# Two transformer layers on one core: shared expert with stationary weights, bias by VectorE, rows fetched across a round's end

### Which function is being tuned?

```python
x = x + _L1_xattn_ref(_layernorm(x), ctx, ...)     # ends with: return ctx @ Wo + bo
x = x + _L1_ffn_ref(_layernorm(x), ...)

def _L1_ffn_ref(hidden_states, gate_w, shared_gate_w, w13, w2, se_gate_up_w, se_down_w):
    gu = x @ se_gate_up_w.T                        # I_sh = 704
    shared = silu(gu[:, :I_sh]) * gu[:, I_sh:] @ se_down_w.T
    shared = shared * sigmoid(x @ shared_gate_w.T)
    weights, sel = top_k(softmax(x @ gate_w.T), 4)
    cw = zeros((M, E)).at[arange(M)[:, None], sel].add(weights)
    for e in range(60):
        gu_e = x @ w13[e].T
        h = silu(gu_e[:, :176]) * gu_e[:, 176:]
        acc = acc + cw[:, e, None] * (h @ w2[e].T)
    return shared + acc
```

### Which lines change?

1. The shared expert is one layer of width 704. The weights are the stationary operand and 512 tokens the moving one, so the hidden layer comes out transposed: 12 units (2 halves of the tokens, 6 chunks of 128 hidden columns, the last of 64), and no transposes between. The routing's turns on TensorE are after unit 0 and in units 3 to 7; the gathers of the first 8 blocks are issued in units 9 to 11.
2. The bias of both output projections is broadcast to 128 partitions and added to `xs` by VectorE, one tile ahead of the projection. The semaphores of the stage before are cleared late in the attention's program on VectorE instead of at its start.
3. In `routed_l1` gathers and their transposes run past a round's end; only the very end waits for everything.
4. The stores of the second split of the queries are issued by SyncE, not by ScalarE.

```diff
         normalised = weighted if SH == 1 else sem("normalised")
-        ow, ob = m.k_tm[:, 0:KD, :], m.k_tm[0:1, KD, :]
+        ow, ob = m.k_tm[:, 0:KD, :], m.k_tm[:, KD, :]
...
                     pe.wait_ge(ow_ld, 16)
-                    pe.wait_ge(ob_ld, 16)
                 pe.wait_ge(at_ready, i + 1)
                 if 0 < i < NT - 1:
                     pe.wait_ge(out_used, i)
-                matmul_tile(nc, ps[:, out_bank(i) + 1, 0:D], m.xT, i, ow, ob, m.ones_row[:]).then_inc(out_ps, 1)
+                matmul_tile(nc, ps[:, out_bank(i) + 1, 0:D], m.xT, i, ow).then_inc(out_ps, 1)
             for n in range(AHEAD * UP):
...
         @block.vector
         def _(dve):
-            m.clear_sems(dve)
             chain = Chain(dve, step)
...
+            def biased(i):
+                if i == 0:
+                    dve.wait_ge(ob_ld, 16)
+                chain.link(nc.vector.tensor_tensor(m.xs[:, i, :], m.xs[:, i, :], ob, ALU.add))
...
                     added(n - OUT - 1)
+                if 0 <= n - OUT < NT - 2:
+                    biased(n - OUT)
+            for i in (NT - 2, NT - 1):
+                biased(i)
+            m.clear_sems(dve)
             for i in (NT - 2, NT - 1):
                 added(i)
...
         written(0)
+        written(1)
         for a in range(2):
             sp.wait_ge(part_dma[a], 2 * 16 * WRITES)
         for u in range(UNIT_BUFS[lay.name]):
...
         square(5)
         mid(1)
         copied(7)
-        act.wait_ge(lo_ready, 2)
-        split_writes(act, m, m.stacks[lay.name], Q_SPLITS[1], part_dma)
         square(6)
         square(7)
...
 ROWS = TOP1 * T
-MASK_STEP, TABLE_STEP = 7, 15
+HALVES, TILES = 2, NT // 2
+UNITS = HALVES * CH
+MASK_UNIT, TABLE_UNIT = 0, 3
+HBUF, YSH = 3, 3
 XBUF, YBUF, FETCH = 11, 4, 8
+FETCH_UNIT, FETCH_AT = UNITS - 3, (0, 2, 5, FETCH)
...
         @block.tensor
         def _(pe):
-            def gate_up(k):
-                i, e = k // SH1, k % SH1
-                if i == 0:
-                    pe.wait_ge(sw_loaded[e], 32)
-                if k >= 2:
-                    pe.wait_ge(silu_done, k - 1)
-                for c in range(KD):
-                    ins = nc.tensor.matmul(ps[:, k % 2, 0:2 * I1], m.xT[:, c, i * P:(i + 1) * P], sw13[:, e, c, :],
-                                           start=(c == 0), stop=(c == KD - 1))
+            def gate_up(q):
+                h, c = q // CH, q % CH
+                if h == 0:
+                    pe.wait_ge(sw_loaded[c], 16)
+                if q >= 2:
+                    pe.wait_ge(silu_done, q - 1)
+                for a in range(2 if c < CH - 1 else 1):
+                    own = slice((2 * c + a) * P, (2 * c + a + 1) * P)
+                    for k in range(KD):
+                        ins = nc.tensor.matmul(ps[:, 2 * (q % 2) + a, :], sw13[:, k, own],
+                                               m.xT[:, k, h * TILES * P:(h + 1) * TILES * P],
+                                               start=(k == 0), stop=(k == KD - 1))
                 ins.then_inc(gu_ps, 1)
-            def turn_hid(k):
-                pe.wait_ge(hid_done, k + 1)
-                if k >= 2:
-                    pe.wait_ge(ht_done, k - 1)
-                for c in range(2):
-                    ins = nc.tensor.transpose(ps[0:HC, 2 + k % 2, c * P:(c + 1) * P],
-                                              hid[:, k % 2, c * HC:(c + 1) * HC], m.ident[:])
-                ins.then_inc(ht_ps, 1)
-
-            def outputs(k):
-                i, e = k // SH1, k % SH1
-                pe.wait_ge(ht_done, k + 1)
-                if e == 0 and i >= 2:
-                    pe.wait_ge(y_copied, i - 1)
-                for c in range(2):
-                    ins = nc.tensor.matmul(ps[:, 4 + i % 2, 0:D], hidT[:, k % 2, c * P:(c + 1) * P], sw2[:, e, c, :],
-                                           start=(e == 0 and c == 0), stop=(e == SH1 - 1 and c == 1))
-                ins.then_inc(y_ps, 1)
+            def outputs(q):
+                h, c = q // CH, q % CH
+                rows = P if c < CH - 1 else LAST
+                pe.wait_ge(hid_done, q + 1)
+                if q == 0:
+                    pe.wait_ge(sw2_loaded, 32)
+                for t in range(TILES):
+                    if c == 0 and h > 0:
+                        pe.wait_ge(y_copied, (h - 1) * TILES + t // 2 * 2 + 2)
+                    if c == 0 and t % 2 == 0:
+                        nc.tensor.matmul(ps[:, 4 + t // 2, :], zeros_bf[:, 0:P], zeros_bf[:], start=True, stop=False)
+                    nc.tensor.matmul(ps[:, 4 + t // 2, (t % 2) * D:(t % 2 + 1) * D],
+                                     hid[0:rows, q % HBUF, t * P:(t + 1) * P], sw2[0:rows, c, :],
+                                     start=False, stop=(c == CH - 1 and t % 2 == 1)).then_inc(y_ps, 1)
...
             gate_up(1)
-            turn_hid(0)
-            for k in range(STEPS):
-                if k + 2 < STEPS:
-                    gate_up(k + 2)
-                if k + 1 < STEPS:
-                    turn_hid(k + 1)
-                outputs(k)
-                if k == MASK_STEP:
+            for q in range(UNITS):
+                if q + 2 < UNITS:
+                    gate_up(q + 2)
+                if TABLE_UNIT < q <= TABLE_UNIT + NT // 2:
+                    table(2 * (q - TABLE_UNIT) - 1)
+                outputs(q)
+                if q == MASK_UNIT:
                     ranks()
-                if TABLE_STEP <= k < TABLE_STEP + NT:
-                    table(k - TABLE_STEP)
+                if TABLE_UNIT <= q < TABLE_UNIT + NT // 2:
+                    table(2 * (q - TABLE_UNIT))
...
+            def silu(q):
+                b, last = 2 * (q % 2), q % CH == CH - 1
+                rows, up = (slice(0, LAST), ps[LAST:2 * LAST, b, :]) if last else (slice(0, P), ps[:, b + 1, :])
+                act.wait_ge(gu_ps, q + 1)
+                if q >= 2:
+                    act.wait_ge(hid_done, q - 1)
+                if q >= HBUF:
+                    act.wait_ge(y_ps, TILES * (q - HBUF + 1))
+                nc.scalar.activation(hid[rows, q % HBUF, :], ps[rows, b, :], ACT.Silu)
+                nc.scalar.copy(lin[rows, q % 2, :], up).then_inc(silu_done, 1)
...
         @block.gpsimd
         def _(pool):
-            def multiply(k):
-                pool.wait_ge(silu_done, k + 1)
-                if k >= 2:
-                    pool.wait_ge(ht_ps, k - 1)
-                nc.gpsimd.tensor_tensor(hid[:, k % 2, :], act_g[:, k % 2, :], lin[:, k % 2, :], ALU.mult
+            def multiply(q):
+                rows = slice(0, P if q % CH < CH - 1 else LAST)
+                pool.wait_ge(silu_done, q + 1)
+                nc.gpsimd.tensor_tensor(hid[rows, q % HBUF, :], hid[rows, q % HBUF, :], lin[rows, q % 2, :], ALU.mult
                                         ).then_inc(hid_done, 1)
             def add_tile(i):
                 pool.wait_ge(y_copied, i + 1)
-                nc.gpsimd.tensor_tensor(m.xs[:, i, :], m.xs[:, i, :], ysh[:, i % 2, :], ALU.add).then_inc(added, 1)
+                nc.gpsimd.tensor_tensor(m.xs[:, i, :], m.xs[:, i, :], ysh[:, i % YSH, :], ALU.add).then_inc(added, 1)
             nc.gpsimd.memset(zero_row, 0.0).then_inc(zero_set, 1)
-            multiply(0)
-            multiply(1)
-            for k in range(STEPS):
-                if k + 2 < STEPS:
-                    multiply(k + 2)
-                if k % SH1 == 2 and k >= SH1:
-                    add_tile(k // SH1 - 1)
-                if STEPS - FETCH <= k + 2 < STEPS:
-                    b = k + 2 - STEPS + FETCH
-                    if b == 0:
-                        pool.wait_ge(row_ready, 1)
-                        pool.wait_ge(m.x_sent, 16 * TOP1)
-                    fetch_rows(nc, m, b)
-            add_tile(NT - 1)
+            for q in range(UNITS):
+                multiply(q)
+                if q % CH == 1 and q > CH:
+                    for t in range(TILES):
+                        add_tile((q // CH - 1) * TILES + t)
+                if q == FETCH_UNIT:
+                    pool.wait_ge(row_ready, 1)
+                    pool.wait_ge(m.x_sent, 16 * TOP1)
+                if q >= FETCH_UNIT:
+                    for b in range(FETCH_AT[q - FETCH_UNIT], FETCH_AT[q - FETCH_UNIT + 1]):
+                        fetch_rows(nc, m, b)
+            for t in range(TILES):
+                add_tile(NT - TILES + t)
...
         block = ctx.enter_context(nc.Block())
         ps = m.ps
-        def all_rounds(eng, run):
+        def all_rounds(eng, run, settled=lambda last: None):
             blocks = eng.value_load(m.over[0:1, 0:1], min_val=0, max_val=OVER)
             run(0, E1)
-            for r in range(FURTHER):
-                with eng.If(blocks > r * ROUND):
-                    run(E1 + r * ROUND, E1 + (r + 1) * ROUND)
+
+            def further(r):
+                if r < FURTHER:
+                    with eng.If(blocks > r * ROUND):
```

(112 more changed lines are left out.)

### What does the profiler show before the change?

The page is one execution under the profiler, slowest core; times in us unless marked ns, Lnnn a source line. Parts: engine busy times, 40 slices in busy tenths (PEclk is TensorE's granted clock), DMA queues, the critical chain, the costliest instruction groups (busy, mean ns, idle before and its releaser), DMA issues. The chain is left out here.

```text
span 856.9 us, 12541 instructions
## 1 busy us (share of the span) xinstructions
PE 716.4 (84%) x3952; PEld 468.8 (55%) x3952; DVE 431.3 (50%) x1166; ACT 334.2 (39%) x738; POOL 300.1 (35%) x468
## 2 busy tenths in 40 slices
PE   1758888887999999965699987999989999995960
PEld 1533444445667666644255545678757777773640
DVE  4667888622415677576766423577413333331226
ACT  1325788743232234113176742432333333331320
POOL 4430111110443232220023330232647777774533
PEclk9976999995899999986599995899999999997885
DMA  3283221004003255535213005970129999995317
GB/s 104 75 275 88 58 58 58 3 1 114 18 1 88 78 136 162 161 78 146 89 51 95 9 1 135 315 169 1 34 48 293 290 280 281 277 291 175 86 53 245
DMA packets 106087, 105.38 MB, mean 123 GB/s; under 512 B 10581, under 2 KB 101112, under 8 KB 106016
## 3 DMA queue, kind: packets, MB, share of 16 engines
q1 hardware_dynamic: 96144, 83.14, 34.2%
q0 software_dynamic: 7424, 19.00, 7.8%
q10 hardware_dynamic: 2448, 2.36, 0.8%
HBM read 76.96 MB, written 27.36 MB: 122 GB/s over the span
## 5 line engine op out<-in xcount | busy, mean ns | idle before, releaser
L723 DVE TENSOR_REDUCE l_mx<-ps 128x2 f32<-128x512 f32 (+2 forms) x256 | 125.1, 549 | 45.1 <-PE ps L593 41.5
L785 ACT ACTIVATE l_prob<-ps 128x1024 f32<-128x1024 f32 x96 | 98.4, 1026 | 29.8 <-PE ps L623 29.6
L593 PE MATMUL ps<-l_ks,l_qs 48*128 48x256 bf16 (+1 forms) x384 | 73.9, 306 | 21.9 <-DVE l_mx L723 14.4
L1222 DVE SCALAR_TENSOR_TENSOR xs<-ps,comb,xs 128x256 f32<-128x256 f32 x128 | 56.0, 482 | 68.7 <-PE ps L962 68.6
L1916 POOL DMA_INDIRECT y_rows<-f_yb,row x72 | 71.0, 986 | 43.0 <-DVE f_yb L2040 29.6
L1591 POOL DMA_INDIRECT xg<-x_rows,row x72 | 71.8, 997 | 28.6 <-issue 18.4
L2026 DVE TENSOR_TENSOR f_hid<-f_act_g,ps 128x176 f32<-128x176 f32 x72 | 24.3, 337 | 109.4 <-ACT f_act_g L2002 109.2
L638 PE MATMUL ps<-l_prob,v 128*9 128x256 f32 (+1 forms) x768 | 71.3, 395 | 1.1 <-ACT l_prob L785 1.1
L1036 POOL TENSOR_TENSOR r_ehid<-r_erelu 128x512 f32<-128x512 f32 x32 | 34.1, 1065 | 81.9 <-ACT r_erelu L1114 81.9
L951 PE MATMUL ps<-xT,f_up 128*128 128x512 f32 x128 | 60.3, 595 | 1.7 <-DMA f_down<-in_L_down 1.7
L962 PE MATMUL ps<-f_down,r_ehid 128*128 128x256 f32 x256 | 60.8, 380 | 0.2
(11 more groups left out here) (255 smaller groups left out, 1311.7 us busy)
## 6 DMA issues: line engine op xcount, KB each, us to landing
ew<-in_L_w SPq DMA_DIRECT2D x18, 704.0 KB
ew13b<-in_L_w SPq DMA_DIRECT2D x12, 704.0 KB
ew<-in_L_w SPq DMA_DIRECT2D x18, 352.0 KB
ew2b<-in_L_w SPq DMA_DIRECT2D x12, 352.0 KB
ew13b<-in_L_w SPq DMA_DIRECT2D x12, 352.0 KB
x_rows<-xn SPq DMA_DIRECT2D x4, 1024.0 KB, 10.8
cs_yt<-y_rows SPq DMA_DIRECT2D x8, 512.0 KB, 7.5
l_k_stacks<-part SPq DMA_DIRECT2D x8, 384.0 KB, 3.2
```

The source lines that it names most:

```text
L593: ins = nc.tensor.matmul(ps[:, score_bank(n) + k, qt * S:(qt + 1) * S], qs[row:row + R, u % NBUF, col, qt * P:(qt + 1) * P], ks[row:row + ...
L723: ins = nc.vector.reduce_max(mx[:, u % 2, :, s, head], one[:, :, lo:hi], AX_X)
L785: nc.scalar.activation(prob[:, n % PROBS, :, :, :].rearrange("p h k q -> p (h k q)"), ps[:, 2 + 2 * (n % 2):4 + 2 * (n % 2), :].rearrange( ...
L1222: nc.vector.scalar_tensor_tensor(m.xs[:, i, :], m.ps[:, 2 + t, 0:D], m.comb[:, i, 2 * g + k // 2:2 * g + k // 2 + 1], m.xs[:, i, :], ALU.m ...
```

### How long did it take before?

| | |
|---|---|
| time, median of 3 | 860.11 us (859.89 to 864.07) |
| profiled execution, its time | 858.66 us |
| its span | 856.9 us |
| TensorE busy | 716.4 us (84%) |
| VectorE / ScalarE / GpSimd busy | 431.3 / 334.2 / 300.1 us |
| mean TensorE clock granted | 0.897 |
| shared gate-up matmuls (L1667) | 128, busy 45.1 us |
| GpSimd's addition of one shared tile (L1783) | 8, 0.72 us each |
| gather of one block by GpSimd (L1591) | 72, 1.0 us each |
| send of one block by GpSimd (L1916) | 72, 1.0 us each |

### What was expected?

TensorE was taken to bound the kernel where the change acts. Shared expert 11 us, round's end 11, bias 4 and stores 1 made 27 us off 860: 833 us, range 825 to 842.

### Did it help?

The edit saved 4.0% of the run time.

The changed kernel takes 825.98 us (median of 10 runs, 823.09 to 828.78) against 860.0 us (10 runs, 856.81 to 864.08): a ratio of 0.960, 95% interval 0.9578 to 0.9622, 34 us less. The profiled execution spans 823.5 us, 33.4 less than before.

What follows compares the result with a forecast made beforehand.

Steps and rivals of the forecast that it cites:

- The direction: Whole kernel: faster than before, with chance 0.95; same 0.02, slower 0.03.
- the shared expert: Shared expert stage: fewer columns and no transposes save 14 us, zeroing costs 1, its end 2; net 11 us.
- the gap between the rounds: Routed stage, between rounds: of 20.9 us the write drain, first gather and three transposes go, saving 13 us.
- bias: Last projections of both attentions: the bias matmul pairs leave TensorE, 4 us in all.
- clears: Semaphore clears moved late in the attention: they fall into VectorE's idle time; no gain of their own given.
- stores: Second split of the queries: ScalarE no longer issues stores between two squares, 1 us, an estimate.
- the round's end: Routed stage: 13 us saved between rounds, 2 us back for GpSimd's alternation and three late transposes; net 11 us.
- The rival: Routed stage, blocks 60 on: weights queue behind gathers and sends, TensorE waits; with a stalled routing table 868 us; slower 0.03.

### Why was the prediction right, and which terms were not?

The forecast was 833 us with 825 to 842; 825.98 us lies in it, just above its lower end. The direction held, and so did the mechanisms of the shared expert and of the gap between the rounds. Of the sizes only the shared expert's was near. The forecast was 3 to 8 us too low for each of bias, clears and stores. It was 3 us too high for the shared expert and 4 us for the round's end. The errors cancelled in part, and that the sum came out inside the range is partly luck.

**What made the kernel faster.** No single part: done one at a time on the kernel before, the bias on VectorE gave 11.8 us, the new shared expert 9.3, the rows past the round's end 5.8, the stores on SyncE 4.0 and the late clears 3.7. That is 34.6 us, and all together gave 34.0. Each of the five is known to 2 or 3 us either way (95%), and within that the parts add up. The largest is the bias: with it alone the kernel took 847.36 us against 859.19.

**The bias was mis-sized: forecast 4 us, measured 11.8.** The forecast counted the two matmul pairs at the end of each attention, "which nothing else hides", and had no term for the pairs of the other six tiles, as if they were hidden. They weren't. While those tiles are projected, TensorE is also what the attention's last heads wait for: in that stretch it is busy throughout (13.4 of 13.4 us in a window of the second attention before the change). Taking out a pair of 0.69 us brought the tiles from every 3.65 us to every 2.88. The profile with the bias alone moved shows the sizes: the five steps between those six tiles are 3.9 us shorter in each attention, 7.8 in all, and the last two tiles of both attentions give some 3.4, near the 4 of the forecast. The Trainium skill, "TensorE: Matmul & The Clock Gate", section "Why this matters for your kernels", says that a single matmul of 32 contraction rows takes the same time as one of 128. The trace agrees, for one row: the bias, of one row and 256 columns, took 0.69 us for its two instructions, and a projection's four of 128 rows and 256 columns 1.03.

**The clears were mis-placed: forecast nothing, measured 3.7 us.** The forecast asked only whether clearing the semaphores fits late in the attention, and not what it held up at its old place, the start. VectorE's timeline had 3.28 us with nothing to wait for right ahead of the second attention's first maxima, and TensorE then stood idle until VectorE. With the clears alone moved, that gap is gone and the kernel is 3.7 us faster.

**The stores: forecast 1 us, measured 4.0 (interval 2.1 to 6.0), of which 1.5 are shown.** With three stores issued by SyncE in place of ScalarE, and nothing else changed, ScalarE's squares of the last two tiles start as soon as their inputs are there, and the second attention's first maxima come 1.5 us earlier. Where the rest comes from stays open. The clock at the end of an attention is one candidate: it differed between profiles also where the programs were the same, by about 1.6 us.

**The shared expert: forecast 11 us, 8.1 in its stage (9.3 with that part alone).** Fewer columns and no transposes gave 11.6 us from its first matmul to its last (89.3 to 77.7), where 13 were forecast: TensorE now waits 1.7 us for the first routing table, although the forecast said that the routing shouldn't hold it up. Behind the last matmul 3.1 us come back, where 2 were forecast, since gathers and four additions are left on GpSimd (TensorE idle for 6.3 us instead of 3.2).

**The round's end: forecast 13 less 2, shown 17 less 10.** The gap between the rounds closed from 20.9 to 3.7 us, further than forecast: the pipeline refills while the old round's last blocks are scaled and sent. But the loss was nearly five times what was forecast, so 7 us were left where 11 were expected. The forecast had both figures, 2.57 us for a gather and a send on GpSimd and 2.49 for a block on TensorE, and still took the first as a small surcharge. A queue that is slower than its producer in each block never catches up. Before the change the last eight blocks of each round had sends only: the last five steps from scaling to scaling of round one took 1.9 us each, and the queue ran empty. Now GpSimd runs 72 blocks without a pause, and the same steps take 2.57 us each. In all, 3.7 us are lost between the first and the last scaling of round one, where VectorE waits for free buffers (3.5 of them in those five steps), 0.6 in round two and 5.3 after the last scaling, together 9.6. Another 0.6 us went to the first block; the kernel with the stores alone moved shows as much there (4.2 us from its first product to its scaling, against 3.5), so that is not the queue. The proof for the end is the changed kernel without the eight gathers that no block uses: GpSimd catches up, the stretch from the last scaling to the end falls from 35.1 to 30.1 us and the kernel to 819.94 us.

**The rival did not come.** The forecast's way to slower was that the weights of the second round would come late, behind gathers and sends, for 868 us, a figure for which it gave no working. They were there: TensorE never waited for weights in the last 80 us; its longest wait for gathered rows there was 1.0 us.

### What carries over to other kernels?

Count the small work of a stretch once for each repetition, and ask for each whether its engine has idle time there; only then call it hidden. For what is moved, look at what waits behind its old place as well as at its new one. When a drain between rounds is taken out, compare the pace of every queue with that of its producer: the drain may be what let the slower one catch up, and work issued ahead for rounds that never come is then paid at the end.

### What did the runs show that I had not expected?

- Clearing the semaphores of the stages before took about 3.3 us of VectorE with no row of its own. In the timeline it is only an idle time put down to "issue", which went when the clears alone were moved.
- GpSimd's rows for gathers and sends are busy 0.97 to 0.99 us and follow each other every 1.29 us, with 0.30 us of "issue" between them; its busy share of 37% hides that its queue set the end of the routed stage: with eight gathers fewer the stretch after the last scaling was 5.0 us shorter. The Trainium skill, "Perfetto Trace Analysis", section "Summary: the profiler window per engine type", says that such a row covers the generating of descriptors and not the movement of data. The trace agrees: before the change the rows of sends last 0.99 us, and the sends landed 6.7 us after their issue (median).
- Before the change TensorE's last projections of the second attention ran at the lower of its two clock levels, 1.2 GHz: the mean granted clock from 512 us to the layer norm is 0.57, after waits of some 0.5 to 1.7 us between short groups of matmuls. The same two bias instructions took 1.22 us there and 0.69 at the higher level. Of the five profiles of kernels with the bias still on TensorE four have 1.22 there, and the one with the stores alone moved 0.69. At the end of the first attention the kernel before had 0.74 and 0.69 us, and the kernel with the routed rows alone changed, whose program is the same up to there, 1.22 us twice; its first attention ended 1.6 us later.
